# Attention outputs turned by VectorE's 32x32 transposes instead of TensorE and ScalarE; an eviction moved in the expert blocks

## What was changed

VectorE transposes each bank of `OP` into `oT` in blocks of 32x32 (`tail_t`), so that each head's eight features and its denominator lie along the free axis. It then divides for the whole pass at once and transposes the result into `aT` (`tail_n`). The rows of `wo` are reordered on the host to the order in which `aT` holds them, and the gate of layer 0 is laid out to match (`gateP`). TensorE's two sorts of turns (`tail_turn`, `tail_an`) and ScalarE's copies (`tail_o`, `tail_a`) are gone. VectorE's order in a pass is changed as shown; in the blocks `leave` moves behind the fourth `low`.

```diff
+            for g in range(HG):
+                dve.tensor_copy(gateP[32 * g:32 * g + 32], gateB[32 * g:32 * g + 32, :, g::HG])
...
-                def tail_n(b, t):
-                    dve.wait_ge(s["oT"], 2 * b + t + 1)
-                    o = OP[:, 1].rearrange("p (h c) -> p h c", c=32)
...
+                def tail_t(b, i):
+                    dve.wait_ge(s["pv"], CH * b + 4 * i + 4)
+                    dve.transpose(oT[:, 2 * i:2 * i + 2, :].rearrange("p j t -> p (j t)"), OP[:, i, :]).then_inc(s["o"], 1)
+
+                def tail_n(b):
+                    dve.drain()
+                    o = oT[:].rearrange("p j (s c) -> p j s c", c=32)
+                    r = rs[:].rearrange("p (j s) o -> p j s o", j=NJ)
+                    dve.reciprocal(r, o[:, :, :, DH:DH + 1])
                     dve.drain()
                     if l == 0:
+                        gate = gateP[:, bass.ds(b, 1), :].rearrange("p o j -> p j o")
+                        dve.tensor_tensor(r[:, :, :, 0], r[:, :, :, 0], gate.to_broadcast([P, NJ, T // 32]), ALU.mult)
                         dve.drain()
+                    dve.tensor_tensor(an[:].rearrange("p (s j) d -> p j s d", j=NJ), o[:, :, :, 0:DH],
+                                      r.to_broadcast([P, NJ, T // 32, DH]), ALU.mult)
+                    dve.drain()
+                    dve.transpose(aT[:], an[:].rearrange("p n d -> p (n d)")).then_inc(s["aT"], 1)
...
                     if l == 0:
+                        if tail:
+                            tail_t(b - 1, 1)
+                            tail_n(b - 1)
                         if nxt:
                             prep_split(b + 1)
                         if tail:
-                            tail_n(b - 1, 0)
-                            tail_n(b - 1, 1)
+                            tail_x(b - 1, second)
+                        tail_t(b, 0)
                         if nxt2:
                             prep_qkv(b + 2)
-                        if tail:
-                            tail_x(b - 1, second)
                     else:
                         if nxt:
                             prep_keys(b + 1, 1 - par)
                         for k in range(12):
-                            if k in (0, 2) and tail:
-                                tail_n(b - 1, k // 2)
+                            if k == 0 and tail:
+                                tail_t(b - 1, 1)
+                            if k == 2 and tail:
+                                tail_n(b - 1)
                             if k == 7 and tail:
                                 tail_x(b - 1, second)
                             if nxt:
                                 prep_max(b + 1, k)
+                            if k == 10:
+                                tail_t(b, 0)
...
                     low(g, 0)
                     low(g, 1)
-                    if g:
-                        leave(g - 1)
                     low(g, 2)
                     if g + 1 < NBLK:
                         take(g + 1)
                     low(g, 3)
+                    if g:
+                        leave(g - 1)
...
                 def tail_wo(b):
-                    pe.wait_ge(s["aE"], b + 1)
+                    pe.wait_ge(s["aT"], b + 1)
...
+    by_group = np.arange(D).reshape(NJ, HG, DH).transpose(1, 0, 2).reshape(-1)
+    a["wo0"], a["wo1"] = c(i["L0_attn_Wo"].T[by_group]), c(i["L1_attn_Wo"][by_group])
```

More of the change, by code:

```diff
@@ L131, in program @@
         gateB = sb("gateB", [P, B, H])
+        gateP = sb("gateP", [P, B, NJ])
         ident = sb("ident", [P, P])
@@ L241, in program @@
                   sems("norm", 3, "z zT h x xin wload0 wload1 whi wlo")]
-        att_s = [sems("att", l, "h proj qkv sT sE score exp pv o oT an aT aE wo wr x vs " + own)
+        att_s = [sems("att", l, "h proj qkv sT sE score exp pv o aT wo wr x vs " + own)
                  for l, own in enumerate(["stack guess rn", "mfill mred mrow kE sel"])]
@@ L638, in prep_again @@
                                            M[:, 0, :].bitcast(F16)[:, cols], ACT.Copy).then_inc(s["sE"], 1)
[L640 to L650, removed]
                 def exp(b, u, first=False):
@@ L661, in one @@
                         exp(b, u, first)
[L662 to L665, removed]
                         if l and u == 1 and nxt:
                             prep(b + 1, 1 - par)
-                        if u == (6 if l else 5):
-                            tail_o(b, 0, first)
                         if l == 0 and u in (5, 6) and nxt:
@@ L673, in one @@
                         prep_again(b + 1, 1 - par)
-                    if l:
-                        tail_o(b, 1)
                 prep(0, 0)
@@ L685, in attention @@
                 one(B - 1, 1, nxt=False)
-                if l == 0:
-                    tail_o(B - 1, 1)
-                tail_a(B - 1)
             def weight_high(n, c):
@@ L1049, in prep_row @@
                                       -1.0 / MSHIFT, None, ALU.mult).then_inc(s["mrow"], 1)
-                def tail_n(b, t):
-                    dve.wait_ge(s["oT"], 2 * b + t + 1)
-                    o = OP[:, 1].rearrange("p (h c) -> p h c", c=32)
-                    r = rs[:, t * H:(t + 1) * H, :]
-                    dve.reciprocal(r, o[:, :, DH:DH + 1])
+                def tail_t(b, i):
[6 more added lines that the diff above has]
+                    dve.reciprocal(r, o[:, :, :, DH:DH + 1])
                     dve.drain()
                     if l == 0:
-                        dve.tensor_tensor(r.rearrange("p h o -> p o h"), r.rearrange("p h o -> p o h"),
-                                          gateB[:, bass.ds(b, 1), :], ALU.mult)
+                        gate = gateP[:, bass.ds(b, 1), :].rearrange("p o j -> p j o")
+                        dve.tensor_tensor(r[:, :, :, 0], r[:, :, :, 0], gate.to_broadcast([P, NJ, T // 32]), ALU.mult)
                         dve.drain()
-                    dve.tensor_tensor(an[:, t * H:(t + 1) * H, :], o[:, :, 0:DH], r.to_broadcast([P, H, DH]),
-                                      ALU.mult).then_inc(s["an"], 1)
+                    dve.tensor_tensor(an[:].rearrange("p (s j) d -> p j s d", j=NJ), o[:, :, :, 0:DH],
+                                      r.to_broadcast([P, NJ, T // 32, DH]), ALU.mult)
+                    dve.drain()
+                    dve.transpose(aT[:], an[:].rearrange("p n d -> p (n d)")).then_inc(s["aT"], 1)
                 def tail_x(b, first=False):
@@ L1134, in attention @@
                 one(B - 1, 1, nxt=False, nxt2=False)
-                tail_n(B - 1, 0)
-                tail_n(B - 1, 1)
+                tail_t(B - 1, 1)
+                tail_n(B - 1)
                 tail_x(B - 1)
@@ L1694, in one0 @@
                         score(b, par, u, first)
-                        if tail and u in (2, 3):
-                            tail_turn(b - 1, u - 2)
-                        if tail and u == 5:
+                        if tail and u == 4:
                             tail_wo(b - 1)
@@ L1702, in one0 @@
                             values(b, par, u - 2, first)
-                        if tail and u == 4:
-                            tail_an(b - 1)
                         if nxt2 and u == 3:
@@ L1719, in one1 @@
                         score(b, par, u, first)
-                        if tail and u == 1:
-                            tail_turn(b - 1, 0)
                         if nxt and u == 1:
@@ L1726, in one1 @@
                         for k in range(done, done + FILLS[u]):
[L1727 to L1730, removed]
                             if tail and k == 6:
@@ L1775, in attention @@
                 pe.wait_ge(s["wr"], B - 1)
-                tail_turn(B - 1, 0)
-                tail_turn(B - 1, 1)
-                tail_an(B - 1)
                 tail_wo(B - 1)
@@ L2016, in layout @@
     a["wqkv1"] = c(np.concatenate([i["L1_attn_Wq"], i["L1_attn_Wkv"]], axis=1))
-    a["wo0"], a["wo1"] = c(i["L0_attn_Wo"].T), c(i["L1_attn_Wo"])
+    by_group = np.arange(D).reshape(NJ, HG, DH).transpose(1, 0, 2).reshape(-1)
+    a["wo0"], a["wo1"] = c(i["L0_attn_Wo"].T[by_group]), c(i["L1_attn_Wo"][by_group])
     a["bqkv0"] = rep(np.concatenate([i["L0_attn_bq"], i["L0_attn_bk"], i["L0_attn_bv"]]))
```

## What the kernel has to compute

```python
# attention, 16 heads of 8 features; in layer 1 dots are masked causally
attn = softmax(dots, axis=-1)
out = einsum('bhij,bhjd->bihd', attn, v)     # layer 0: out * gate[b, h]
x = x + ga * (out.reshape(b, 256, 128) @ Wo + bo)   # bo in layer 0 alone
# experts of layer 1: the two best of 8 for each token
h = relu(einsum('nc,ecf->nef', xf, W1) + b1)
y = einsum('nef,efc->nec', h, W2) + b2
x = x + gb * einsum('nec,ne->nc', y, comb)
```

## Where the time went without the edit

| | before |
|---|---|
| time, median of 3 runs (lowest to highest) | 2355.3 us (2353.75 to 2356.61) |
| the profiled execution: time, span | 2354.71 us, 2352.7 us |
| mean granted clock of TensorE | 0.878 |
| busy: TensorE, VectorE, ScalarE, GpSimd | 1797.4, 1381.9, 1194.0, 907.0 us |
| TensorE, turns of the value sums (L1671, 512) | 84.2 us |
| TensorE, turns back (L1678), 48 from 280 to 830 us | 10.8 us |
| ScalarE, copies of a bank (L645), 47 from 280 to 830 us | 28.1 us |

### Its profile

The page is one execution under the profiler, slowest core; times in us unless marked ns, Lnnn a source line. Parts: engine busy times, 40 slices in busy tenths (PEclk is TensorE's granted clock), DMA queues, the critical chain, the costliest instruction groups (busy, mean ns, idle before and its releaser), DMA issues.

```text
span 2352.7 us, 46761 instructions
## 1 busy us (share of the span) xinstructions
PE 1797.4 (76%) x14634; PEld 973.8 (41%) x14634; DVE 1381.9 (59%) x3633; ACT 1194.0 (51%) x1780; POOL 907.0 (39%) x1789
## 2 busy tenths in 40 slices
PE   3878988988866988779999999999745027777770
PEld 2834444444453333334444444444434014555550
DVE  5455565565477877846666666666555215444456
ACT  1347667666645878624444444444454015555550
POOL 1233323333122333433444344444347744444444
PEclk9999999999956999759999999999855558888885
DMA  4097000000010000000000000000111112111117
GB/s 139 14 357 260 0 0 0 0 0 0 1 45 9 1 0 0 36 1 1 0 0 0 0 0 0 0 0 0 58 60 54 53 51 61 58 57 56 56 47 223
DMA packets 59021, 99.89 MB, mean 42 GB/s; under 512 B 8690, under 2 KB 25970, under 8 KB 57908
## 3 DMA queue, kind: packets, MB, share of 16 engines
q1 hardware_dynamic: 47216, 78.87, 10.2%
q0 software_dynamic: 9088, 18.89, 2.3%
q10 hardware_dynamic: 2628, 1.00, 0.2%
HBM read 38.84 MB, written 59.90 MB: 42 GB/s over the span
## 4 chain that ended last, share of the span: by engine, by line
PE 34%; DVE 6%; POOL 6%; issue 4%; DVEq 3%; ACT 2%; DMA 1%; POOLq 1%; SPq 0%; ACTq 0%
PE OP L1657 6%; PE SP L1937 6%; PE OP L1952 5%; POOL h_dram L393 5%; PE M L1616 4%; PE M L1572 2%; PE M L1586 2%; DVE mx L1042 2%; PE SP L1637 2%; PE M L1612 2%; DVEq L1294 2%; PE M L1607 2%; ACT shared L637 1%; DVE ksT L1282 1%; PE OP L1686 1%
## 5 line engine op out<-in xcount | busy, mean ns | idle before, releaser
L656 ACT ACTIVATE pt<-SP 128x1024 f32<-128x1024 f32 (+1 forms) x512 | 459.7, 921 | 364.9 <-PE SP L1637 364.7
L1657 PE MATMUL OP<-pt,vs 128*32 128x256 f32 (+1 forms) x4096 | 434.3, 362 | 15.3 <-ACT pt L656 13.8
L1042 DVE TENSOR_REDUCE mx<-M 128x2 f32<-128x512 f32 (+1 forms) x384 | 257.1, 691 | 118.0 <-PE M L1616 114.7
L1657 PEld LDWEIGHTS OP<-pt,vs 128*32 128x32 f32 x4096 | 176.8, 110 | 182.2 <-issue 50.6
L403 POOL DMA_INDIRECT y_dram<-hT,dest x156 | 159.1, 1020 | 224.8 <-DVE hT L1309 188.7
L751 ACT ACTIVATE pt<-SP,b 128x512 f16<-128x512 f32 x156 | 107.2, 687 | 265.2 <-PE SP L1937 264.9
L1937 PE MATMUL SP<-ksT,shared 128*128 128x512 f16 x468 | 146.0, 443 | 79.3 <-DVE ksT L1282 79.3
L475 POOL TENSOR_SCALAR_AFFINE_SELECT pt<-pt 128x256 f32<-128x256 f32 x512 | 196.0, 407 | 0.0
L1637 PE MATMUL SP<-shared,ksT 32*128 32x256 f16 (+1 forms) x2048 | 172.1, 262 | 2.4 <-ACT ksT L629 1.2
L472 POOL TENSOR_TENSOR spare<-ones 128x1 f32<-128x1 f32 x256 | 49.4, 193 | 309.0 <-ACT pt L656 308.9
L1616 PE MATMUL M<-ksT,shared 24*128 24x128 f16 (+1 forms) x1024 | 153.4, 250 | 0.0
(11 more groups left out here) (267 smaller groups left out, 3343.4 us busy)
## 6 DMA issues: line engine op xcount, KB each, us to landing
h_dram<-shared SPq DMA_DIRECT2D x8, 4488.0 KB, 34.2
hT<-h_dram SPq DMA_DIRECT2D x39, 264.0 KB, 2.7
rows<-g_dram SPq DMA_DIRECT2D x4, 2048.0 KB, 7.1
pt<-y_dram SPq DMA_DIRECT2D x32, 256.0 KB, 3.8
x_sb<-in_x SPq DMA_DIRECT2D x8, 512.0 KB, 9.0
pt<-in_w SPq DMA_DIRECT2D x4, 1024.0 KB, 7.0
out<-x_sb SPq DMA_DIRECT2D x16, 256.0 KB, 3.1
y_dram<-hT,dest POOLq DMA_INDIRECT x156, 2.2
```

The source lines that it names most:

```text
L656: act.activation(pt[:, u % 4, :, 0:W], SP[u % 2][:, :, 0:W], ACT.Exp, scale=SCALE).then_inc(s["exp"], 1)
L1042: dve.tensor_reduce(to, M[:, k % 2, :].rearrange("p (j k) -> p j k", j=2 if k < 8 else 4), AX.X, ALU.max).then_inc(s["mred"], 1)
L1657: last = pe.matmul(OP[32 * g:32 * g + 32, j // 2, c + q0:c + T], vs[:, par, k, HG * j + g, :], pt[:, u % 4, i, k * T:k * T + T - q0], star ...
```

## Expected

Three stretches were to decide: the two attentions, 32 passes each, and the last layer's 39 blocks. The sum was 2355 - 100 + 32 + 3 = 2290 us, 8 in 10 between 2250 and 2328.

## On the chip

The edit cost 5.1% of the run time.

The kernel after the change takes 2473.86 us, median of 8 runs (2470.57 to 2479.51), against 2354.51 us for the kernel before in the same comparison: ratio 1.0511, 95% interval 1.0498 to 1.0523. The prediction of 2290 us with a gain of 65 us met a loss of 119 us. The profiled execution took 2480.57 us, with a span of 2478.8 us and a mean granted clock of 0.773.

The account below looks back on a forecast made before the run.

Parts of the forecast that it names:

- Second attention: Second attention, 32 passes: the new tail in one piece moves the fifth maximum about 1 us later, 32 us more.
- The stated way to a slower kernel: Both attentions: lower TensorE clock, 128 us more over 64 passes; blocks give back only 77 us: 2406 us; slower 0.04.
- Blocks: Last layer's 39 blocks: eviction moved later removes pauses, part of the clock returns; 38 x 2.65 = 100 us less.
- First attention: First attention, 32 passes: new wait of about 2 us against 1.8 us of turns gone, about 0.

## Looking back

### Why the prediction was wrong

**The main cause.** The change left TensorE with longer pauses at the start of each pass of the second attention, and its granted clock fell from 1.00 to 0.69 over that stage, which went from 653.0 to 900.7 us. With the changed tail cut in three on VectorE and TensorE given twelve transposes a pass that nobody reads, the stage took 649.9 us at a clock of 1.00 and the kernel 2225.7 us instead of 2473.9, although TensorE then had more to do. The other way round, the old kernel with 1.65 us more of useless VectorE work a pass, so that TensorE waits 1.87 us for one of VectorE's reductions, took 2667 us instead of 2355, at 0.67.

**Second attention: forecast 32 us more, measured 248 us more.** The forecast said that the new tail, which VectorE runs in one piece between two of its reductions, delays by 1 us the products that TensorE makes for the fifth reduction of a pass (the fifth maximum). It does: they start 6.15 us after the turn of the stacks, TensorE's transposes of the next pass's queries and keys (1412.99 to 1419.14); before the change it was 5.16 us (1414.06 to 1419.22). With the waits filled by transposes that nobody reads, a pass at full clock with the tail in one piece took 21.36 us against 20.38. The step that failed was the price of that wait, put at its own length with TensorE's clock left at 1. A pass now takes 900.7 / 32 = 28.1 us on average, 7.7 more: 1.0 of delay and 6.7 of clock, since after the pause TensorE runs for some 20 us at the lower level, where eight value products (attention weights times values) take 1.50 us instead of 0.84. The forecast had also read the turns as work in front of a wait and so worth nothing when removed. They were worth more: they filled a wait. Without them the pause ahead of the turn of the stacks grew from 0.77 to 1.36 us, and when the tail was cut in three but this pause stayed bare, the clock was still 0.76 and the kernel at 2374.8 us; with transposes that nobody reads put into this pause and ahead of two of the maxima, the clock was 1.00.

TensorE's clock is read at two levels here, 0.50 and 1.00, which are 1.2 and 2.4 GHz. The Trainium skill (TensorE: Matmul & The Clock Gate, section "HAM oscillation — how this bites in real kernels") tells of a kernel whose clock fell again in every turn of its loop for the waits between. The trace agrees, pass by pass, with waits for VectorE in place of transfers; but its pauses, 1.36 and 1.52 us in a pass, are shorter than the waits in that section, and the clock fell all the same.

**The stated way to a slower kernel: right in kind, wrong in size and chance.** It was that the new waits lower the clock in both attentions, by 2 us a pass over 64 passes, while the blocks give back only their 77 us of pauses: 2406 us, with a chance of 0.04 for slower. The clock did fall in both (to 0.91 and 0.69), but time was lost in the second attention alone, 6.7 us a pass to the clock, and the blocks gave back 125 us. The blocks of the same profile had shown the price: pauses of 2.07 us a block, a clock of 0.87, and blocks of 8.4 or 10 us for the same work. The forecast used this to credit the blocks with a better clock, and did not charge the attention with a worse one in its sum.

**Blocks: forecast 100 us less, measured 125 us less.** The mechanism held: the copy of the next block's tokens no longer waits behind the eviction, and TensorE's wait for it went from 77.2 us in 349 us to 2.0 us in all. Only the size was off: a block takes 6.14 us, not 6.7, as the clock came back in full (1.00 from 2190 us on). With the eviction moved alone the kernel took 2230.9 us, 124 us under the one before.

**First attention: forecast about 0, measured +0.4 us.** The forecast set 1.8 us of saved turns against a new wait for VectorE of 2 us. The wait came: TensorE waits 1.76 to 2.11 us a pass ahead of the turn of the stacks. But the clock fell here too, to 0.91, which the forecast's sum left out: successive passes took 15.18 us (517.71 to 532.89) and 17.59 us (532.89 to 550.48), against 15.95 before. A gain of 0.8 us at full clock, not forecast, and the loss at the lower one cancel, so that the right number is in part luck. This was read from the trace only; no run filled these pauses.

**The sum.** 0.4 + 247.7 - 125.1 = 123 us, of 126 us between the two spans.

### What to carry to other kernels

Price a new wait of the matrix engine twice: its own length, and, if the pauses bring its clock down, the work behind it at half the clock. Before you remove work from an engine that waits, look for what it fills: ten short transposes a pass were dull but stood in the gaps, and taking them out with a longer step on another engine cost far more than they did. When a stage gets longer after a change that shortened the engine's program, compare the granted clock of the stage and the duration of one unchanged instruction before looking for new dependences.

### What the runs showed of the hardware

- A wait of 1.87 us in place of next to none at that spot, with the 0.8 and 0.4 us pauses ahead of it unchanged, took the second attention's clock from 1.00 to 0.67; 1.65 us of VectorE work a pass cost 9.7 us a pass ((963.3 - 653.0) / 32).
- The clock does not fall in every pass at the same pauses. With the tail in three pieces, a pass of 20.24 us at full clock and the next one, in which the clock fell to 0.50, began with the same pause (1.36 and 1.35 us). Nor does the length of one pause decide alone: 1.76 to 2.11 us a pass left the first attention at 0.91, while 1.36 and 1.52 us a pass took the second to 0.69. What does decide, the runs don't show.
- VectorE's 32x32 transposes cost what its other passes over as many elements do: 0.71 us for 128x512 f32 out of the value sums' bank (a reduction of that size: 0.69) and 0.45 us for 128x256 (a product: 0.41 to 0.50).
